# First stage of a perceiver layer: weights rounded in pairs, folding mixed with queries

## What was changed

The down weights are rounded in 12 pairs of pieces (1 MB) instead of 24 pieces. Magnitudes are made by ScalarE, and the rounding is done in place, in `c`. The load of a pair waits for `w_free`. TensorE and ScalarE run through an unrolled order: two head pairs are folded between the transposes, and each later head pair is folded between the query halves of the head pair two before it; magnitudes and the sums of the ternary weights stand between them on ScalarE. Weights of the first four heads are loaded from ScalarE's queue and no longer from SP's, and loads past the last head and the last piece are dropped.

```diff
-        w = sb(st, "w", [P, 2, BLK, BLK])
-        c = sb(st, "c", [P, 2, BLK, BLK], BF16)
-        shifted = sb(st, "shifted", [P, BLK, BLK])
-        q = sb(st, "q", [P, 2, BLK, BLK], BF16)
+        w = sb(st, "w", [P, 2, 2, BLK, BLK])
+        c = sb(st, "c", [P, 2, 2, BLK, BLK], BF16)
...
-        shifted_ready = sig("shifted_ready")
+        c_ready, w_free = sig("c_ready"), sig("w_free", ahead=2)
...
@@ sync
-                def load(i, u):
-                    sp.wait_ge(shifted_ready.sem, shifted_ready.at(2 * i + u + 1))
-                    sp.dma_start(w[:, u, :, :], a["down"][(2 * i + u + 2) % DNE])\
-                        .then_inc(w_in[u].sem, 16)
...
+                def load(n, v):
+                    sp.wait_ge(w_free.sem, w_free.at(n))
+                    sp.dma_start(w[:, v, :, :, :], a["down"][bass.ds(2 * n, 2)]
+                                 .rearrange("m p j o -> p m j o")).then_inc(w_in[v].sem, 16)
+                def store(n, v):
+                    sp.wait_ge(q_ready.sem, q_ready.at(n + 1))
+                    sp.dma_start(down_q[bass.ds(2 * n, 2)].rearrange("m p e -> p m e"),
+                                 c[:, v, :, :, :].rearrange("p m j o -> p m (j o)"))\
+                        .then_inc(q_stored[v].sem, 16)
+                for n in range(2):
+                    load(n, n)
+                for n in range(2, PAIRS):
+                    load(n, n % 2)
+                    store(n - 2, n % 2)
+                    if n >= 5 and n - 5 < 4:
+                        first.load(sp, a, n - 5)
...
@@ vector
+                w_free.open(dve)
...
-                def piece(u, i):
...
+                def pair(n, v):
+                    dve.wait_ge(c_ready.sem, c_ready.at(n + 1))
+                    largest(dve, order, c[:, v, :, :, :], most[:, :, :, :], amax[:, :, :], order)
+                    dve.wait_ge(order.sem, order.so_far())
+                    block_scales(dve, order, amax[:, :, :], p2[:, :, :], low_e[:, :, :], top[:, :, :],
+                                 low[:, :, :])
+                    dve.tensor_tensor(out=c[:, v, :, :, :], in0=c[:, v, :, :, :],
+                                      in1=over_middle(low_e[:, :, :], BLK), op=ALU.max)\
+                        .then_inc(order.sem, order.one())
+                    dve.wait_ge(order.sem, order.so_far())
+                    dve.scalar_tensor_tensor(out=w[:, v, :, :, :], in0=c[:, v, :, :, :], scalar=W_SHIFT,
+                                             in1=w[:, v, :, :, :], op0=ALU.mult, op1=ALU.add)\
+                        .then_inc(order.sem, order.one())
+                    dve.wait_ge(order.sem, order.so_far())
+                    dve.scalar_tensor_tensor(out=c[:, v, :, :, :], in0=c[:, v, :, :, :], scalar=-W_SHIFT,
+                                             in1=w[:, v, :, :, :], op0=ALU.mult, op1=ALU.add)\
+                        .then_inc(w_free.sem, 1)
+                    dve.wait_ge(w_free.sem, w_free.at(n + 1))
...
@@ scalar
+                def magnitude(n):
+                    v = n % 2
+                    act.wait_ge(w_in[v].sem, w_in[v].at(n // 2 + 1))
+                    act.wait_ge(q_stored[v].sem, q_stored[v].at(n // 2))
+                    act.activation(c[:, v, :, :, :].rearrange("p m j o -> p (m j o)"),
+                                   w[:, v, :, :, :].rearrange("p m j o -> p (m j o)")
+                                   .bitcast(BF16)[:, 1::2], ACT.Abs).then_inc(c_ready.sem, 1)
...
+                for i in range(NT // 2):
+                    transposed(i)
+                    if i == 0:
+                        for v in range(4):
+                            load_head(act, v, v)
+                    if i in (1, 2):
+                        small_out(i - 1)
+                        folded(i - 1)
+                act.wait_ge(turned.sem, turned.at(2 * NT))
+                for v in range(4):
+                    load_raw(v, v)
+                for n in range(2):
+                    magnitude(n)
+                for pair in range(2, H // 2):
+                    m = pair - 2
+                    small_out(pair)
+                    query_half(m, 0)
+                    if 2 * pair - 2 < PAIRS:
+                        magnitude(2 * pair - 2)
+                    absolute(m, (0, 1))
+                    folded(pair)
+                    query_half(m, 1)
+                    send_query(m)
+                    if 2 * pair - 1 < PAIRS:
+                        magnitude(2 * pair - 1)
+                    absolute(m, (2, 3))
+                for m in range(H // 2 - 2, H // 2):
+                    for hf in range(2):
+                        query_half(m, hf)
+                    send_query(m)
+                    if m + H // 2 < PAIRS:
+                        magnitude(m + H // 2)
+                    absolute(m, (0, 1, 2, 3))
...
@@ tensor
+                for i in range(NT // 2):
+                    transposed(i)
+                    if i in (1, 2):
+                        small(i - 1)
+                        folding(i - 1)
+                for pair in range(2, H // 2):
+                    small(pair)
+                    query_half(pair - 2, 0)
+                    folding(pair)
+                    query_half(pair - 2, 1)
+                for m in range(H // 2 - 2, H // 2):
                     for hf in range(2):
-                        n = 2 * m + hf
...
+                        query_half(m, hf)
```

More of the change, by code:

```diff
@@ L358, in fold_and_query @@
         qr = sb(st, "qr", [P, 2, N])
-        w = sb(st, "w", [P, 2, BLK, BLK])
-        c = sb(st, "c", [P, 2, BLK, BLK], BF16)
-        shifted = sb(st, "shifted", [P, BLK, BLK])
-        q = sb(st, "q", [P, 2, BLK, BLK], BF16)
-        most = sb(st, "most", [P, BLK // 2, BLK], BF16)
+        w = sb(st, "w", [P, 2, 2, BLK, BLK])
+        c = sb(st, "c", [P, 2, 2, BLK, BLK], BF16)
+        most = sb(st, "most", [P, 2, BLK // 2, BLK], BF16)
         amax = sb(st, "amax", [P, 2, BLK], BF16)
@@ L398, in fold_and_query @@
         end_made = first.end_made
-        wsum = sig("wsum")
-        SUMMED, OVER = 1, 2
+        SUMMED, OVER = 7, 8
+        PAIRS = DNE // 2
         dve_order = es.enter_context(nc.semaphore("p1_dve_order"))
@@ L419, in _ @@
                         sp.dma_start(x[:, u, :], x_v[2 * i + u]).then_inc(x_in[u].sem, 16)
[L420 to L424, removed]
-                def load(i, u):
-                    sp.wait_ge(shifted_ready.sem, shifted_ready.at(2 * i + u + 1))
-                    sp.dma_start(w[:, u, :, :], a["down"][(2 * i + u + 2) % DNE])\
-                        .then_inc(w_in[u].sem, 16)
[L433 to L452, removed]
+                def load(n, v):
[14 more added lines that the diff above has]
+                        first.load(sp, a, n - 5)
+                for n in range(PAIRS - 2, PAIRS):
+                    store(n, n % 2)
                 sp.wait_ge(end_made.sem, END_ROPED)
@@ L456, in _ @@
                 sp.wait_ge(end_made.sem, END_STORED)
-                for u in range(2):
-                    sp.wait_ge(q_stored[u].sem, q_stored[u].at(DNE // 2))
-                    sp.wait_ge(w_in[u].sem, w_in[u].at(DNE // 2 + 1))
+                for v in range(2):
+                    sp.wait_ge(q_stored[v].sem, q_stored[v].at(PAIRS // 2))
             @block.gpsimd
@@ L515, in _ @@
                 order.start(base)
-                def piece(u, i):
-                    k = 2 * i + u
-                    dve.wait_ge(w_in[u].sem, w_in[u].at(i + 1))
-                    magnitudes(dve, w[:, u, :, :], c[:, u, :, :]).then_inc(order.sem, order.one())
+                def pair(n, v):
+                    dve.wait_ge(c_ready.sem, c_ready.at(n + 1))
+                    largest(dve, order, c[:, v, :, :, :], most[:, :, :, :], amax[:, :, :], order)
                     dve.wait_ge(order.sem, order.so_far())
-                    largest(dve, order, c[:, u, :, :], most[:, :, :], amax[:, u, :], order)
-                    dve.wait_ge(order.sem, order.so_far())
[L525 to L533, removed]
@@ L535, in _ @@
-                base, per = order.so_far(), 2 * (1 + 5 + 4 + 1 + 2)
-                with dve.Fori(0, DNE // 2) as i:
+                    block_scales(dve, order, amax[:, :, :], p2[:, :, :], low_e[:, :, :], top[:, :, :],
[3 more added lines that the diff above has]
+                        .then_inc(order.sem, order.one())
@@ new lines, in pair @@
+                    dve.wait_ge(w_free.sem, w_free.at(n + 1))
+                    dve.tensor_tensor(out=c[:, v, :, :, :], in0=c[:, v, :, :, :],
+                                      in1=over_middle(top[:, :, :], BLK), op=ALU.min)\
+                        .then_inc(order.sem, order.one())
+                    dve.wait_ge(order.sem, order.so_far())
+                    dve.tensor_tensor(out=c[:, v, :, :, :], in0=c[:, v, :, :, :],
+                                      in1=over_middle(low[:, :, :], BLK), op=ALU.max)\
+                        .then_inc(q_ready.sem, 1)
```

(106 more changed lines are left out.)

## What the kernel has to compute

```python
hidden_q = _layernorm(x)                                        # 1024 rows of 1024
q_hk  = (hidden_q @ Wq.T).reshape(b, s, H, K)                   # 16 heads of 128
q_big = einsum('bshk,hkq->bshq', q_hk, w_kc_q)
q_r   = einsum('bshq,hqr->bhsr', q_big, W_qr)                   # 64 a head
...
scale = 1.0 / clip(mean(abs(w)), 1e-05)                         # ternary weights
...
amax  = max(abs(block of 32))                                   # _q_w(w_down)
scale = exp2(clip(floor(log2(amax)) - 2, -127, 127))
q     = _quantize_elem(block / scale, 2, 1.0, 6.0) * scale
```

## The kernel as it stood

| | |
|---|---|
| time, median of 3 runs | 1767.96 us (1757.0 to 1777.96) |
| the profiled execution's own time | 1776.84 us |
| its span | 1775.0 us |
| mean granted clock of TensorE | 0.892 |
| busy: PE, PE weight loads, DVE, ACT, POOL | 1453.5, 887.3, 1319.2, 655.4, 115.9 us |
| share of TensorE's time in the span | 82% |
| HBM read, written | 201.16 MB, 58.75 MB |

### Its profile

One profiled execution on the slowest core, in us unless ns is written; L12 is line 12 of the kernel. 1 busy time (PEld: TensorE's weight loads), 2 busy tenths in 40 slices (PEclk: granted clock), 3 DMA queues, 4 the chain that ended last, 5 costly groups with the idle time before them and its releaser, 6 DMA issues. The chain is left out here.

```text
span 1775.0 us, 24574 instructions
## 1 busy us (share of the span) xinstructions
PE 1453.5 (82%) x6792; PEld 887.3 (50%) x6792; DVE 1319.2 (74%) x2498; ACT 655.4 (37%) x1289; POOL 115.9 (7%) x184
## 2 busy tenths in 40 slices
PE   4999976878778878777999957788754988986998
PEld 3994444656656656653444424454431433334554
DVE  5897848999999999951988882668765999997111
ACT  3112355666576666640222222444331222223000
POOL 1000000000000000000000000000000323222000
PEclk7559988999899999988999977999977999988999
DMA  5789965536536545545545552010105351110111
GB/s 200 269 297 356 353 216 193 172 113 219 191 106 206 192 145 178 188 148 209 181 166 189 172 206 71 25 60 30 59 30 194 126 183 65 64 55 24 47 59 59
DMA packets 116250, 266.95 MB, mean 150 GB/s; under 512 B 11056, under 2 KB 40144, under 8 KB 113520
## 3 DMA queue, kind: packets, MB, share of 16 engines
q1 hardware_dynamic: 92016, 191.99, 31.6%
q10 hardware_dynamic: 24192, 74.46, 11.4%
HBM read 201.16 MB, written 58.75 MB: 146 GB/s over the span
## 5 line engine op out<-in xcount | busy, mean ns | idle before, releaser
L2101 PE MATMUL psum<-gu,x 128*128 128x512 bf16 x1024 | 233.2, 392 | 34.2 <-DVE silu L2044 21.8
L1364 PE MATMUL psum<-big,lat 128*128 128x512 f32 x512 | 223.7, 598 | 16.4 <-DMA lat<-latent_d 16.4
L2101 PEld LDWEIGHTS psum<-gu,x 128*128 x1024 | 102.9, 101 | 164.2 <-issue 51.8
L1364 PEld LDWEIGHTS psum<-big,lat 128*128 128x128 f32 x512 | 97.7, 192 | 137.1 <-issue 137.1
L1081 PE MATMUL psum<-at_t,kr 128*128 128x512 f32 x256 | 129.1, 651 | 42.1 <-ACT at_t L966 42.1
L1062 PE MATMUL psum<-kr_t,qs 128*128 128x257 f32 x512 | 117.5, 381 | 7.7 <-ACT qs L926 5.1
L1749 PE MATMUL psum<-big,xq_t 128*128 128x512 bf16 x384 | 96.2, 408 | 26.6 <-DVE x L1698 20.9
L658 PE MATMUL psum<-big 128*128 128x512 f32 x256 | 112.4, 602 | 0.8 <-ACT big L580 0.8
L2130 PE MATMUL psum<-down,shared 128*128 128x512 bf16 x512 | 111.1, 379 | 0.2
L1984 ACT ACTIVATE mid<-mq 128x512 bf16 (+1 forms) x64 | 40.3, 630 | 191.1 <-POOL mq L283 191.1
L1062 PEld LDWEIGHTS psum<-kr_t,qs 128*128 128x128 f32 x512 | 95.5, 190 | 30.2 <-issue 12.8
(11 more groups left out here) (185 smaller groups left out, 2668.8 us busy)
## 6 DMA issues: line engine op xcount, KB each, us to landing
w<-in_gate_up SPq DMA_DIRECT2D x18, 1024.0 KB, 5.7
rows<-in_bit_w ACTq DMA_DIRECT2D x32, 512.0 KB, 8.0
big<-in_gate_up SPq DMA_DIRECT2D x16, 1024.0 KB, 8.9
gate_up_q<-q SPq DMA_DIRECT2D x32, 512.0 KB, 3.5
raw<-in_bit_w ACTq DMA_DIRECT2D x32, 512.0 KB, 6.1
gu<-gate_up_q SPq DMA_DIRECT2D x16, 1024.0 KB, 6.9
w<-in_down SPq DMA_DIRECT2D x26, 512.0 KB, 5.9
kv<-in_ctx SPq DMA_DIRECT2D x36, 256.0 KB, 3.3
```

The source lines that it names most:

```text
L1364: ins = pe.matmul(banks[2 * u + hf], lat[:, u, h, :], wo[:, h, hf * 512:(hf + 1) * 512], start=h == 0, stop=h == H - 1)
L2101: ins = pe.matmul(banks[2 * s + half], x3[:, t, c, :], gu[:, v, half:2 * PPC:2, c * P:(c + 1) * P], start=c == 0, stop=c == JL - 1)
```

## Timing with the edit

The edit cost 3.9% of the run time.

The change makes the kernel slower: 1837.82 us median of 4 runs (1835.18 to 1841.48) against 1767.76 us of the kernel before (4 runs, 1757.0 to 1777.96), a ratio of 1.0394 (95% interval 1.0349 to 1.0439). The profiled execution after took 1841.48 us, with a span of 1839.7 us and a mean granted clock (the share of TensorE's full clock that the chip granted) of 0.886. The profiled execution of before is one of its long ones, 1776.84 us at a clock of 0.892: of the 13 runs of that kernel made with the experiments, ten took 1760.52 to 1767.96 us at 0.896 to 0.905 and three 1776.33 to 1778.61 us at 0.891 to 0.893.

What follows compares the result with a forecast made beforehand. First stage, before bound by TensorE, now by a serial chain of load, magnitude and rounding: 60 + 2 + 209 + 41, about 312 us against 249, 63 us more. Forecast 1,830 us, between 1,795 and 1,862.

Steps and rivals of the forecast that it cites:

- The main cause: Down-weight loads, first stage: pair n's load waits for n real releases, so the second buffer no longer runs ahead.
- The link of the chain: Per pair of down weights: load 8 to 10 us, ScalarE magnitude 1.92, then VectorE's rounding operations; about 19 us.
- ScalarE's order hands the wait on: First stage: ScalarE works in order, so folds and query copies stand behind the chain's waits, and TensorE with them.
- The sum of the stage: First stage, to the last query copy: about 312 us against 249, 63 us more.
- the rows with two folded pairs: Stage's beginning: ends near 60 us, from 40 and some 24 of folding, less idle time filled.
- the first magnitude: ScalarE's first magnitude of the down weights, after the rows: 2 us in the stage's sum.
- eleven links: Successive turns of load, magnitude and rounding, about 19 us a pair: 209 us in the stage's sum.
- the end: After the links: the last folding and five query halves of 7 us, 41 us together.
- The other side: First stage: loads land early, chain hides behind TensorE, which ends 24 us sooner; about 1,740 us; faster by over 1%: 0.09.

## Review

### Why the prediction was right

**The main cause.** The changed kernel is 70.1 us slower in the median because the load of a pair waits until the pair just before it has been released, although its buffer is free one pair sooner. The semaphore starts with two units and `at(n)` adds two, so that `at(n)` asks for n real releases, where filling the buffer of pair n-2 needs n-1. With `n - 1` in place of `n`, and nothing else altered, the kernel took 1758.22 us in place of 1837.82 us, which is below the 1765.6 us of the kernel before. The prediction read this from the code: no row of before showed it.

**The link of the chain was sized right in sum.** The prediction let load, magnitude and rounding of each pair follow one after another, at 19 us a pair: 8 to 10 us for the load, 1.9 us for the magnitude and 8.8 us on VectorE up to the release. Measured were 19.1 us; in two turns VectorE's part was 8.5 us, the magnitude's 1.9 us, and the time from release to magnitude 6.9 and 10.9 us. One term is not what it was called, and that it fits is luck: the load itself lands in 6.0 us, less than the 8 to 10 us taken from another load of the same size, and the magnitude then waits for the store issued behind it, since the rounding is done in place. With the store issued before the load a pair took 17.1 us and the kernel 1814.61 us.

**ScalarE's order hands the wait on, as forecast.** Folds and query copies stood behind the magnitudes, and TensorE lost 76.0 us in front of its foldings. With the magnitudes on VectorE and the same late load, TensorE was done at 196.8 us in place of 308.5, the stage ended with VectorE at 264.6, and the kernel took 1794.08 us. The Trainium skill says in "PSUM — Partial Sum Buffer", section "Engine vs sequencer instructions", that the queues of ScalarE and VectorE are strictly first in, first out; the trace agrees: a folding that TensorE ended at 120.2 us was copied from 130.16 us on, behind a magnitude for which ScalarE had sat idle for 11.57 us.

**The sum of the stage.** Forecast were 60 us for the rows with two folded pairs, 2 for the first magnitude, 209 for eleven links and 41 for the end, 312 us against 249: 63 us more. Measured: the first magnitude runs from 53.89 us, the last one, eleven links and 205.4 us later, ends at 261.2, and the last query copy comes at 308.56: 59 us more. The start was 6 us too long: the first pair folded among the rows took 3.24 and 3.74 us, where in the trace of before a pair takes 5.22 and 7.04. The links were 4 us too long together. The end was 6 us too short: 3.3 us of other ScalarE work stood before the last folding, which took 7.1 us, and the five query halves took 37.1, begun at a granted clock of 0.50 after TensorE's wait of 10.4 us (268 to 275 us) and at 1.00 from 281 us on. That these errors nearly cancel is luck; none of them is large enough to change the outcome.

**What lies outside the stage.** The spans differ by 5.0 us more than the stage, nearly all of it in the feed-forward part: its first matmul comes 60.0 us later than before, its last 64.7. The medians differ by 70.1 us, the profiled executions by 64.7, as that of before was 9.1 us above its median and that of after 3.7. With the magnitudes on VectorE, too, the profiled execution was longer than that of before by more (18.1 us) than its stage (9.2 us). None of these remainders was followed up, and no cause is shown for them.

**The other side.** The prediction's rival was that the loads land early enough for the chain to hide behind TensorE, whose work would end 24 us sooner, at about 1,740 us (24 us off the median before would be 1,744). With the load one pair sooner the stage ends 22.6 us before that of the old kernel, as such a case would have it, but the kernel gained only 7.4 us in the median (1758.22 against 1765.6). In the traces 19.2 of the 22.6 us are left at the first matmul after cross attention, 16.5 at the end of the gate and up matmuls and 16.4 between the spans. The step from there to 7.4 us lies in the executions that were profiled: that of before took 1776.84 us, 11.2 us above the median beside it, the other one 1760.36 us, 2.1 us above its own. In which stages the execution of before was longer than usual is open, and so is how much of the 22.6 us a usual one would show.

### What to carry to other kernels

Where a semaphore starts with a head start for its buffers, write down for one concrete n which event frees the buffer that is filled, and count it: a wait that is one event too strict passes for double buffering and turns two buffers into one. A wait's named releaser is the transfer that came last; look next at what the queue of that transfer waited for (here 201.2 us for a release), before the transfer is blamed or moved. And when work that depends on a DMA is put into the order of an engine that also empties PSUM, its late moments become TensorE's.

### What the runs showed of the hardware

The prediction had no term for TensorE's clock during the folding, and it differs by a factor of two. The groups of TensorE in the kernel before, 45 to 140 us, where it folds alone, and then in the kernel with the magnitudes on VectorE, 55 to 185 us, where the same matmuls of 64 columns stand between queries (count, busy us, mean ns), with the window of the first stretch ahead of them:

```profile
45.00:140.00 95.00, 94.21 (x432) 92.44 (x432) 84.91 (x184) 12.91 (x31) 0.00 (x0) 0.50 0.84 290
```

```profile
L644 PE MATMUL psum<-m_sb,wq 128*128 128x64 f32 x256 | 56.3, 421 | 0.0
L635 PE MATMUL psum<-wqr,kcq 128*128 128x64 f32 x172 | 38.4, 421 | 0.0
```

```profile
L677 PE MATMUL psum<-m_sb,wq 128*128 128x64 f32 x192 | 22.1, 273 | 0.0
L666 PE MATMUL psum<-wqr,kcq 128*128 128x64 f32 x120 | 13.9, 273 | 0.0
```

Folding alone, TensorE is busy for 94.21 of 95 us (its weight loads for 92.44) at a granted clock of 0.50, which is the lower level of 1.2 GHz; between queries the clock is 1.00 (2.4 GHz), and one matmul's record takes 273 ns in place of 421. The Trainium skill, "TensorE: Matmul & The Clock Gate", section "What's actually happening", says that activity of the array releases the throttle. Here a stretch in which TensorE is idle for only 0.8 us by the records stays at the lower level. Why is not shown by these runs, and each kernel has one trace. In the change itself, where TensorE waits for pieces, the mix ran between 0.65 and 0.84 of the clock in windows of 30 us from 60 to 240 us, and with the load one pair sooner between 0.80 and 1.00 from 60 to 210 us, so that this gain too was partly lost to the late load.
